# Attention scores in two row tiles of 64 rows, two masked key copies instead of four

## The edit

The two halves of the rows now hold two heads each, with high and low parts in 32-row pieces. A chunk's heads are numbered differently for this, the rows of the output weights are loaded in eight transfers by head instead of one, and the mask has two columns and repeats every 32 rows. The scores of a half come from a matmul over its 64 rows alone. Four matmuls of 512 columns over 128 rows become four of 512 over 64 rows; two of 512 columns become four of 256 over 64 rows, the halves of which are issued apart. `k_high` and `k_low` make two copies instead of four. `q_high` is two operations on 128 rows instead of two on 64. `q_low` is four operations on 32 rows instead of two on 64, and begins after both of `q_high`.

```diff
-    return 2 * QH * (c // 2) + 2 * j + c % 2
+    return 2 * QH * (c // 2) + QH * (c % 2) + 2 * (j % 2) + j // 2
...
-        kb2 = [sb(f"kb{i}", [P, QH, B], F32R) for i in "hl"]
+        kb2 = [sb(f"kb{i}", [P, KB, B], F32R) for i in "hl"]
...
+            for j in range(QH):
+                for e in range(2):
+                    rows = slice(32 * j + DH0 * e, 32 * j + DH0 * e + DH0)
+                    head = chunk_head(e, j)
+                    sp.dma_start(wo_raw[rows, :, :], wo.rearrange("(c h d) n -> h d c n", c=KC, d=DH0)[head]).then_inc(wo_in, 16)
...
             def q_high(b, k):
                 act.wait_ge(q_ps, 2 * b + k + 1)
                 for e in range(2):
-                    rows = slice(64 * e, 64 * e + 64)
-                    nc.scalar.activation(q_rows(rows, k)(rows), q_bank(k)[rows, :].rearrange("p (c n) -> p c n", c=2),
+                    nc.scalar.activation(q_part(slice(0, P), k, e), q_bank(k).rearrange("p (c n) -> p c n", c=2),
                                          ACT.Copy).then_inc(q_hi, 1)
 
             def k_high(b):
                 act.wait_ge(k_ps, b + 1)
-                for j in range(QH):
+                for j in range(KB):
...
             def q_low(b, k):
+                dve.wait_ge(q_hi, 4 * b + 2 * k + 2)
                 for e in range(2):
-                    dve.wait_ge(q_hi, 4 * b + 2 * k + e + 1)
-                    rows, other = slice(64 * e, 64 * e + 64), slice(64 - 64 * e, 128 - 64 * e)
-                    pick = q_rows(rows, k)
-                    nc.vector.tensor_tensor(pick(other), q_bank(k)[rows, :].rearrange("p (c n) -> p c n", c=2),
-                                            pick(rows).bitcast(F32), ALU.subtract).then_inc(q_lo, 1)
+                    for h in range(2):
+                        rows, other = (slice(64 * h + 32 * i, 64 * h + 32 * i + 32) for i in (e, 1 - e))
+                        nc.vector.tensor_tensor(q_part(other, k, e), q_bank(k)[rows, :].rearrange("p (c n) -> p c n", c=2),
+                                                q_part(rows, k, e).bitcast(F32), ALU.subtract).then_inc(q_lo, 1)
 
             def k_low(b):
-                dve.wait_ge(kb_hi, QH * (b + 1))
-                for j in range(QH):
+                dve.wait_ge(kb_hi, KB * (b + 1))
+                for j in range(KB):
...
+            def half_rows(h):
+
+                return slice(64 * h, 64 * h + 64)
+
             def scores1(g, c):
 
-                for j2 in range(2):
-                    if not (isinstance(g, int) and g == 0):
-                        pe.wait_ge(max1, QH * g - 2 + 2 * j2)
-                    nc.tensor.matmul(ps_s1[:, j2, :], q2[:, c, P:2 * P], kb2[0][:, 2 * j2:2 * j2 + 2, :],
-                                     start=True, stop=False)
-                    last = nc.tensor.matmul(ps_s1[:, j2, :], q2[:, c, P:2 * P], kb2[1][:, 2 * j2:2 * j2 + 2, :],
-                                            start=False, stop=True)
+                for i in range(2):
+                    for h in range(2):
+                        if i == 0 and not (isinstance(g, int) and g == 0):
+                            pe.wait_ge(max1, QH * g - 2 + 2 * h)
+                        last = nc.tensor.matmul(ps_s1[:, h, :], q2[half_rows(h), c, P:2 * P], kb2[i][half_rows(h), :, :],
+                                                start=i == 0, stop=i == 1)
                 last.then_inc(s1_ps, 1)
 
-            def scores0(g, c):
-                if not (isinstance(g, int) and g == 0):
+            def scores0(g, c, h, last_part):
+
+                if last_part:
+                    pe.wait_ge(s0_part, g + 1)
+                elif not (isinstance(g, int) and g == 0):
                     pe.wait_ge(max0, QH * g)
-                nc.tensor.matmul(ps_s0[:], q2[:, c, 0:P], kb2[0][:, :, 0:P], start=True, stop=False)
-                nc.tensor.matmul(ps_s0[:], q2[:, c, 0:P], kb2[1][:, :, 0:P], start=False, stop=True).then_inc(s0_ps, 1)
+                for i in range(2):
+                    last = nc.tensor.matmul(ps_s0[:, B * h:B * h + B], q2[half_rows(h), c, 0:P],
+                                            kb2[i][half_rows(h), :, 0:P], start=i == 0, stop=i == 1)
+                last.then_inc(s0_ps if last_part else s0_part, 1)
 
             def first_scores(b):
-                pe.wait_ge(q_lo, 4 * b + 2)
-                pe.wait_ge(kb_lo, QH * b + QH)
+                pe.wait_ge(q_lo, 8 * b + 4)
+                pe.wait_ge(kb_lo, KB * b + KB)
+                scores0(NC0 * b, 0, 0, False)
                 scores1(NC0 * b, 0)
-                scores0(NC0 * b, 0)
+                scores0(NC0 * b, 0, 1, True)
...
-                    if c + 1 < NC0:
+                        pe.wait_ge(q_lo, 8 * b + 8)
+                    if c + 1 < NC0 and not lagging:
+                        scores0(g + 1, c + 1, 0, False)
                         scores1(g + 1, c + 1)
-                    if lagging:
+                        scores0(g + 1, c + 1, 1, True)
+                    elif c + 1 < NC0:
+                        scores1(g + 1, c + 1)
+                        scores0(g + 1, c + 1, 1, False)
                         transposed(tb, tc, 2)
-                    if c + 1 < NC0:
-                        scores0(g + 1, c + 1)
+                        scores0(g + 1, c + 1, 0, True)
+                    elif lagging:
+                        transposed(tb, tc, 2)
```

More of the change, by code:

```diff
@@ L283, in product3 @@
     return nc.tensor.matmul(out, a[1], b[0], start=False, stop=last, skip_group_check=True)
+KB = 2
 def chunk_head(c, j):
-    return 2 * QH * (c // 2) + 2 * j + c % 2
+    return 2 * QH * (c // 2) + QH * (c % 2) + 2 * (j % 2) + j // 2
 def attention0(nc, sh, hidden, wq, wkv, wo, ffn, ln_w, latent, dec_w, dec_b):
@@ L311, in attention0 @@
         bias = sb("bias", [P, H0, B])
-        own_rows = sb("own_rows", [P, QH])
+        own_parts, own_sums = sb("own_parts", [P, 4, KB]), sb("own_sums", [P, 2, KB])
+        own_rows = sb("own_rows", [P, KB])
         xs = sb("xs", [P, 2, D])
@@ L344, in attention0 @@
         vt_ps, vt_sb = sem("vt_ps"), sem("vt_sb")
-        s1_ps, s0_ps = sem("s1_ps"), sem("s0_ps")
+        s1_ps, s0_ps, s0_part = sem("s1_ps"), sem("s0_ps"), sem("s0_part")
         max1, max0 = sem("max1"), sem("max0")
@@ L381, in v_bank, with q_part @@
             return ps_y[:, 0 if isinstance(b, int) and b == 0 else 1, 0:B]
-        def q_rows(rows, k):
-            return lambda r: q2[r, :, :].rearrange("p (c e) n -> p c e n", e=2)[:, 2 * k:2 * k + 2, rows.start // 64, :]
+        def q_part(rows, k, e):
+            return q2[rows, :, :].rearrange("p (c e) n -> p c e n", e=2)[:, 2 * k:2 * k + 2, e, :]
         @block.sync
@@ L394, in _ @@
                              wq.rearrange("(c p) n -> p c n", p=P)[:, 2 * i:2 * i + 2, :]).then_inc(wq_in[i], 16)
-            sp.dma_start(wo_raw[:], wo.rearrange("(c p) n -> p c n", p=P)).then_inc(wo_in, 16)
+            for j in range(QH):
[3 more added lines that the diff above has]
+                    sp.dma_start(wo_raw[rows, :, :], wo.rearrange("(c h d) n -> h d c n", c=KC, d=DH0)[head]).then_inc(wo_in, 16)
             sp.dma_start(sh.x[:], x_view).then_inc(x_in, 16)
@@ L417, in _ @@
             own.link(nc.gpsimd.memset(sh.mhalf[:], -0.5))
[L418 to L424, removed]
+            own.link(nc.gpsimd.memset(own_parts[:], SCALE0))
+            own.link(nc.gpsimd.affine_select(out=own_parts[:], in_=own_parts[:], compare_op=ALU.is_ge, fill=0.0, base=0,
+                                             pattern=[[-2 * DH0, 4], [-DH0, KB]], channel_multiplier=1))
+            own.link(nc.gpsimd.affine_select(out=own_parts[:], in_=own_parts[:], compare_op=ALU.is_ge, fill=0.0,
+                                             base=DH0 - 1, pattern=[[2 * DH0, 4], [DH0, KB]], channel_multiplier=-1))
+            own.link(nc.gpsimd.tensor_tensor(own_sums[:], own_parts[:, 0:2, :], own_parts[:, 2:4, :], ALU.add))
+            own.link(nc.gpsimd.tensor_tensor(own_rows[:], own_sums[:, 0, :], own_sums[:, 1, :], ALU.add))
             own.link(nc.gpsimd.iota(distance_i[:], pattern=[[1, B]], base=-P, channel_multiplier=-1))
@@ L474, in wo_high @@
             def wo_high(kcs):
-                act.wait_ge(wo_in, 16)
+                act.wait_ge(wo_in, 8 * 16)
                 for kc in kcs:
@@ L737, in values @@
                 if isinstance(b, int) and b == 0:
-                    pe.wait_ge(q_lo, 2)
+                    pe.wait_ge(q_lo, 4)
                 else:
-                    pe.wait_ge(q_lo, 4 * b + 4)
+                    pe.wait_ge(q_lo, 8 * b + 8)
                 for kc in range(KC):
@@ L748, in values_back @@
                 if isinstance(b, int) and b == 0:
-                    pe.wait_ge(q_lo, 4)
+                    pe.wait_ge(q_lo, 8)
                 for t in range(2):
@@ L828, in projected @@
                     elif t == 0:
-                        pe.wait_ge(kb_lo, QH * (b + 2))
```

(1 more changed line is left out.)

## What the kernel has to compute

```python
q = (hidden_states @ Wq).reshape(b, s, NUM_HEADS, HEAD_DIM)
kv = hidden_states @ Wkv
k, v = (kv[..., :HEAD_DIM], kv[..., HEAD_DIM:])
scores = jnp.einsum('bqhd,bkd->bhqk', q, k) * scale
...
scores = jnp.where(causal[None, None], scores + bias[None], -jnp.inf)
attn = jax.nn.softmax(scores, axis=-1)
out = jnp.einsum('bhqk,bkd->bqhd', attn, v).reshape(b, s, h)
return out @ Wo
```

## The kernel as it stood

| what | value |
|---|---|
| median of three runs | 900.6 us |
| profiled execution, its own time | 898.68 us |
| span in the profile | 897.0 us |
| busy over the span: TensorE, VectorE, ScalarE, GpSimd | 95%, 76%, 50%, 43% |
| 20 to 35 us (first batch): TensorE, VectorE, ScalarE busy | 11.44, 13.96, 11.49 of 15 us, granted clock 0.81 |
| 115 to 165 us (batches in full flow): the same | 48.13, 35.97, 46.83 of 50 us, granted clock 1.00 |

### Profiler output for the unedited kernel

The page is one execution under the profiler, slowest core; times in us unless marked ns, Lnnn a source line. Parts: engine busy times, 40 slices in busy tenths (PEclk is TensorE's granted clock), DMA queues, the critical chain, the costliest instruction groups (busy, mean ns, idle before and its releaser), DMA issues. The chain is left out here.

```text
span 897.0 us, 14102 instructions
## 1 busy us (share of the span) xinstructions
PE 848.6 (95%) x4856; PEld 701.1 (78%) x4856; DVE 678.7 (76%) x1379; ACT 449.6 (50%) x1113; POOL 385.7 (43%) x278
## 2 busy tenths in 40 slices
PE   8789999997999999999988999999999999999987
PEld 7477777765888888888877888888887877888765
DVE  6976767785754556654379888888899999999876
ACT  6789899986433335333454333333443433343414
POOL 1555454552210000000325666665574766676634
PEclk9899999999999999999999999999999999999999
DMA  8000000000233324332313333222223333232002
GB/s 298 24 25 1 26 0 0 1 1 24 72 105 105 105 73 138 123 98 94 104 61 118 118 118 114 85 106 106 79 98 117 118 118 118 89 117 83 8 1 94
DMA packets 20148, 73.64 MB, mean 82 GB/s; under 512 B 3841, under 2 KB 4353, under 8 KB 16129
## 3 DMA queue, kind: packets, MB, share of 16 engines
q1 hardware_dynamic: 20096, 72.99, 23.5%
HBM read 70.88 MB, written 2.10 MB: 81 GB/s over the span
## 5 line engine op out<-in xcount | busy, mean ns | idle before, releaser
L445 POOL TENSOR_TENSOR a_p<-a_p,a_rinv 128x512 f32<-128x512 f32 (+1 forms) x63 | 91.9, 1480 | 103.0 <-DVE a_rinv L635 103.0
L177 POOL TENSOR_TENSOR a_wq0l<-a_q_raw,a_wq0h 128x768 fp32r<-128x768 f32 x32 | 62.8, 1977 | 145.5 <-ACT a_wq0h L149 145.5
L497 ACT ACTIVATE a_p<-a_sc,a_nmax 128x256 f32<-128x256 f32 (+1 forms) x256 | 112.9, 451 | 5.5 <-DVE a_nmax L608 5.3
L1106 DVE SCALAR_TENSOR_TENSOR f_gated<-f_th,banks 128x512 f32<-128x512 f32 x28 | 19.2, 687 | 91.2 <-ACT f_th L1016 91.2
L177 POOL TENSOR_TENSOR a_wq1l<-a_q_raw,a_wq1h 128x768 fp32r<-128x768 f32 x32 | 63.2, 1990 | 56.9 <-ACT a_wq1h L149 56.9
L608 DVE CUSTOM_DVE_ANT_0 a_sc<-a_ps_s,a_bias 128x256 f32<-128x256 f32 (+1 forms) x256 | 74.4, 348 | 7.9 <-PE a_ps_s L761 7.3
L1016 ACT ACTIVATE f_th<-banks 128x512 f32<-128x512 f32 x28 | 16.7, 598 | 111.3 <-PE banks L283 111.3
L1578 DVE TENSOR_TENSOR early<-banks,early 128x1536 f32<-128x1536 f32 (+2 forms) x48 | 58.6, 1220 | 15.8 <-PE banks L283 14.1
L972 POOL TENSOR_TENSOR f_ln_rstd<-f_ln_ve,mhalf 128x2 f32<-128x2 f32 x4 | 2.8, 696 | 143.2 <-DVE f_ln_ve L215 143.2
L1585 DVE TENSOR_REDUCE a_sc<-early 128x12 f32<-128x1536 f32 (+2 forms) x48 | 58.2, 1212 | 0.6
L799 PE MATMUL a_ps_t<-ident,a_p 128*128 128x128 f32 x384 | 54.9, 279 | 2.3 <-ACT a_pt_k L519 1.9
(11 more groups left out here) (320 smaller groups left out, 2791.8 us busy)
## 6 DMA issues: line engine op xcount, KB each, us to landing
a_q_raw<-wqkv SPq DMA_DIRECT2D x15, 1536.0 KB, 6.4
a_p_raw<-wproj SPq DMA_DIRECT2D x16, 1024.0 KB, 4.8
gu_raw<-ffn SPq DMA_DIRECT2D x28, 512.0 KB, 4.0
early<-ffn SPq DMA_DIRECT2D x28, 256.0 KB, 2.6
x<-hidden SPq DMA_DIRECT2D x1, 2048.0 KB, 13.3
out<-x SPq DMA_DIRECT2D x8, 256.0 KB, 2.0
a_xs<-hidden SPq DMA_DIRECT2D x3, 512.0 KB, 3.5
a_q_raw<-wqkv SPq DMA_DIRECT2D x4, 384.0 KB, 3.5
```

Source lines behind the costliest of these rows:

```text
L177: self.nc.gpsimd.tensor_tensor(self.wq2[e][1][:, kc, :], self.q_raw[:, kc, :], self.wq2[e][0][:, kc, :].bitcast(F32), ALU.subtract).then_i ...
L445: nc.gpsimd.tensor_tensor(p[:, c % 2, :, :], p[:, c % 2, :, :], spread(rinv[:, c % 2, t, :], 2, p.shape[-1]), ALU.mult).then_inc(done, 1)
L497: last = nc.scalar.activation(p[:, c % 2, j, :], s[:, c % 2, j, :], ACT.Exp, scale=-1.0, bias=nmax[:, c % 2, j:j + 1], accum_out=rsum[:, c ...
```

## A guess before measuring

The prediction took ScalarE to bound attention 0, with VectorE the limit in the first batch. Batch ends 2.7 us plus first batch 2.9 us minus 3.5 us returned made about 2 us slower: 902.6 us, range 897 to 907.

## Measured

New time over old: 1.0261, so slower.

The changed kernel takes 925.4 us (920.61 to 927.04, four runs) where the kernel before took 900.91 us beside it: 1.0261 times as long, 95% interval 1.0211 to 1.0311. That is 24.5 us slower. The profiled execution spans 925.3 us (before: 897.0); these two executions lie further apart than the medians. The span grows inside attention 0 almost alone: the first exponential of its last chunk starts at 231.32 us instead of 204.41 us, 26.9 us later; the remaining 1.4 us come behind it. Of the 26.9 us, 5.1 lie ahead of the first exponential of all, 7.0 in the first batch, 3.9 in the second, 5.2 in the third and 5.7 in the fourth. Chunks are counted from 0 here, as in the code.

A forecast was written before the change was run, and what follows sets the result against it.

The forecast's parts named there:

- row tiles give 0.45 us per chunk on TensorE, 3.5 us of it back in all: Attention 0 scores: paired row tiles save 0.45 us in each of 32 chunks, some 14 us of TensorE; 3.5 us returns.
- ScalarE sets the pace, TensorE is close behind.: Attention 0 in full flow, 115 to 165 us: ScalarE busy 46.83 of 50 us, TensorE 48.13 us with overlaps counted.
- 2.9 in the first batch: First batch, VectorE the limit: `q_low` costs about 1.5 us before the first scores and 1.4 us before a later chunk's.
- 0.9 at each of three batch ends: Batch ends: `q_low` ends about 1.7 us later, shorter `k_high` gives back 0.8 us; 2.7 us lost over three boundaries.
- the row tiles don't overlap and nothing comes back: Score matmuls on TensorE: without overlap of the row tiles no time returns, giving 906 us; no chance of its own stated.
- TensorE holds the heavy chunks and most of the 0.45 us comes back: Projection and next-batch query chunks: TensorE limits, 10 of 14 us return against 5.6 lost, 896 us; no own chance stated.

## Looking back

### Why the prediction was wrong

The main cause of the 24.5 us is the score matmuls in row tiles, the very part that was meant to save time. With the load and the low parts put back and only the row tiles left, the kernel took 909.55 us, 8.5 us over the 901.0 us of the kernel before; with only the score matmuls put back to all 128 rows it took 909.54 us where the whole change took 925.4. The rest are the low parts (alone 5.5 us), the load in eight pieces (2.6 us more on top of the row tiles, 912.1 against 909.55, and 3.1 us on top of the low parts, 909.54 against 906.47) and some 7 to 8 us that appear only when they meet. The size of this last part is rough: the 95% intervals are 19 to 28 us for the whole change, 5.1 to 11.3 us for the row tiles alone and 3.2 to 8.6 us for the low parts alone. With the load in one piece, row tiles and low parts together cost 21.0 us by the medians where the two alone add to 14.0, but 22.6 against 19.0 us by the profiled spans.

- **The step that failed: row tiles give 0.45 us per chunk on TensorE, 3.5 us of it back in all.** The premise held: two matmuls over 64 rows of 512 columns started together and four took about 0.58 us (0.34 to the second pair, about 0.24 for it) instead of 1.01. But the sum counted columns, and put at nothing the work at the borders between row-tiled and full-array matmuls and a wait for VectorE. With only the row tiles left, a chunk in which TensorE waited for nothing lost 0.28 us. The columns saved were worth 0.41 us there. Against them the four borders took about 0.7 us, nearly 0.2 us each: the eight transposes ahead of the scores took 1.02 us instead of 0.85, the four between them 0.58 instead of 0.36, the last 256-column matmul ahead of a border 0.21 instead of 0.12 (twice), and the first product behind the scores 0.34 instead of 0.23. Before, the six score matmuls of a chunk formed two groups in the same tiling as the transposes around them; now each chunk crosses four such borders. The Trainium skill, "TensorEngine Tiling (Array Packing)", Key Properties, says that changing the tiling mode, not just the tile, drains TensorE, and that different tiles run in parallel; the trace agrees with both, nearly 0.2 us at a border and pairs that start together.
- **The wait came with the new order.** One half of the first half's scores was moved ahead of the transposes, and in chunks 1 and 2 of the eight (counted from 0) it waits for VectorE's maxima, which makes these chunks 0.61 and 0.64 us longer instead of 0.28. From chunk 1 to chunk 5 the row tiles alone cost 1.8 us in the second and in the third batch (23.85 against 22.05 us), about 1.1 of it by the borders and 0.7 by the wait. In the fourth batch it is 3.9 us, beside a stretch at 1.2 GHz. Putting both parts behind the transposes again left those chunks at 24.54 us, no shorter than 24.08: the wait for the maxima was gone, but the second part then waited for the first in every chunk (0.33 us from start to start instead of 0.12).
- **"ScalarE sets the pace, TensorE is close behind."** Both set it. In chunk 1 of the third batch TensorE before went from one product with the values (121.07 us) to the next (126.11 us) with no idle time that counted, in the same 5.04 us as ScalarE. Savings on TensorE alone could give little, as predicted, but losses on TensorE came through in full; the sum had no term for that.
- **The low parts: the places were right, one size was not.** 5.6 us was predicted for the four operations (2.9 in the first batch, 0.9 at each of three batch ends). Left alone they cost 5.5 us by the medians, and a batch's end went from 9.56 to 10.54 us, 0.98 us. But in the two profiles, which lie further apart than the medians (904.9 and 897.0 us), the first batch alone had lost 5.2 us by its chunk 6 (60.13 against 54.96 us): 2.2 us before the first exponential instead of 1.5, 2.3 us ahead of the third chunk instead of 1.4, and 0.75 us in the chunk between them, which lay in a stretch at 1.2 GHz. The total agrees in part by luck. So does the 0.9 us: its terms, 1.4 us for the operations and 0.6 for their later start, make 2.0 and not the 1.7 that the sum went on with. By the rows the low parts ended 1.65 us later, counted from the start of the high parts (4.03 against 2.38 us), since they began only 0.2 us later.
- **The load in eight pieces was overlooked.** It was named nowhere in the sum. The DMA engines moved 154 to 192 GB/s during it instead of 368 to 379, so ScalarE waited 4.83 us for it, ahead of the queries' high parts, which need none of it. With the load alone put back the first exponentials started at 20.24 us instead of 23.60 (before: 18.54) and the kernel took 921.39 us.
- **The parts were added as if they did not meet.** The parts alone add to about 17 us (8.5, 5.5 and about 3), measured are 24.5. In the whole change's profile TensorE is at 1.2 GHz for 34.1 us instead of 6.8; with only the low parts it is 10.2 us, with only the row tiles 20.5 us. Ahead of such stretches the rows show TensorE idle (4.81 us ahead of 21.32 us and 4.54 us ahead of 37.97 us, both times until the low parts are done; before 0.78 and 3.11 us) or working with gaps (208 to 211 us, where it waits for VectorE's maxima and is busy for 0.63, 0.49 and 0.74 of three microseconds). In the fourth batch one stretch, 211 to 218 us, goes with a chunk of 11.07 us instead of 7.10; with only the row tiles left that chunk took 9.62 us already, so not all of this is the meeting. That the missing 7 to 8 us are the clock is argued, not shown, since no run changed the clock alone.
- **The two named ways to other times.** One was that the row tiles don't overlap and nothing comes back (906 us). They overlapped, and the loss came at the borders, outside the range of 897 to 907 us. The other was that TensorE holds the heavy chunks and most of the 0.45 us comes back (896 us). TensorE did hold them, but it had more to do and not less: chunk 4 went from 6.69 to 6.97 us.

### What to carry to other kernels

Halving the columns with row tiles pays only if row-tiled matmuls stand in long runs: count how often the tiling changes in a stage, take nearly 0.2 us for each, and set it against the columns saved (here 0.41 us per chunk against 0.7 us for four changes). Matmuls that are moved ahead to stand in such a run may wait there for what they need (0.3 us in two of four chunks here). A layout that a matmul asks for is paid for by those who fill it: look at the engines that write it (twice the operations here) and at the loads (eight transfers of 16 rows at half the rate), and at what stands behind each in its engine's program. When a change adds small delays on both sides of TensorE, price them together and look at its granted clock, since they can go with more time at half clock (34.1 us here instead of 6.8).

### What the runs showed of the hardware

- Four changes between matmuls over 64 rows and full-array work cost about 0.7 us in a chunk at a granted clock of 1.00: eight transposes took 1.02 us up to a row-tiled matmul (136.88 to 137.90 us with only the row tiles left) and 0.85 us up to one over 128 rows (132.16 to 133.01 us before), four transposes between two changes 0.58 instead of 0.36 us, the first product behind row-tiled matmuls 0.34 instead of 0.23 us.
- While 1 MB was loaded to 128 rows in one transfer, the DMA engines moved 368 to 379 GB/s; while the same bytes came in eight transfers of 16 rows each, 154 to 192 GB/s, with the DMA engines shown as just as busy.
- TensorE fell to half clock without a long idle stretch: in the kernel after it was idle for no more than 0.9 us at a time between 204 and 211 us, and from about 211 us on the granted clock was 0.50 for nearly 7 us. It was busy for 0.63, 0.49 and 0.74 us of the three microseconds from 208 to 211 us.
